# A loop over the middle strips, the depthwise taps moved by half a strip, and one copy fewer per transform step

## The chip, the cores and the metric

The kernel runs on one core of a Trainium2 chip. The metric is the device time of one execution in microseconds (us); lower is better. Three timed executions of the kernel before gave a median of 8605.15 us (8599.92 to 8619.17). The engines are TensorE (PE in the profile, its weight loads PEld), VectorE (DVE), ScalarE (ACT), GpSimd (POOL) and SyncE (SP, which only issues DMAs here). Each engine runs its own instruction stream, in order; streams meet only at semaphores.

## The reference, cut to what matters

Input x is 8 images of 256 channels, 96x96 pixels, fp32. For each image:

```python
freq_norm = (|dct2(x)| - min) / (max + 1e-6)        # over all images: a 96x96 energy map each
noise_mask = sigmoid(1 - local_energy) * noise_global   # one 96x96 map per image
# window attention: windows of 12x12 = 144 tokens, 8 heads of 32 channels
attn = softmax(q @ k.T * SCALE + bias)
out = (attn @ v) @ proj_w.T + proj_b
# 3x3 depthwise convolution of x, times the mask, is added
x_lpe = (conv2d(x, lpe_w, groups=C, pad=1) + lpe_b) * lpe_scale * noise_mask
x_attn_img = out + x_lpe
freq2 = dct2(x_attn_img)
gate = sigmoid(5 * (abs(freq2) - freq2.mean(axis=(2, 3))))
y = conv1x1(x + idct2(freq2 * gate), fr_w)
result = gelu(batchnorm(y))                          # batch norm over all images
```

## The kernel before, in words

**Stages.** First comes the energy map of all images (up to about 830 us; TensorE runs a loop of 15 turns there). Then a loop over the 8 images, written once and taken by every engine as a hardware loop (line 1025 on TensorE, 758 on VectorE, 529 on ScalarE, 410 on GpSimd). One image is three stages: the attention stage (for the second image from about 1754 to 2408 us), the transform stage (two DCTs, gate, inverse DCT; to 2573 us), and the 1x1 convolution (to 2683 us). After the last image comes the batch norm with GELU.

**Attention.** An image is cut into 8 strips of 12 rows. A strip is 4 pairs of windows, which with two head groups make 16 tiles, t = 0 to 15. For each tile TensorE computes scores, transposes the probabilities and multiplies them with v; VectorE adds the bias to the scores (`scores_out`, 3 tiles ahead), copies a part of the transposed probabilities out (`pt_out`, for the tile before) and takes reciprocals (`recip`); ScalarE computes the exponentials (`exps`) and other copies; GpSimd scales by the reciprocal (`normalise`) and gathers windows from the strip in SBUF (`windows`). The projection of a strip's 12 rows follows one strip later, one row in each of the tiles 2 to 7 and 10 to 15 (`row_at`): TensorE's `row` writes a bank of PSUM that the scores of head 3 share, VectorE's `row_masked` (line 818) and `row_added` (line 824) take it out into A. So TensorE's score of head 3 waits for `a_row`, which `row_added` gives. The rows of an image's last strip follow after its tile 15, without other work.

**The depthwise convolution.** 9 taps by 2 channel tiles by 2 halves of a strip (6 rows each) are 36 VectorE instructions per strip (lines 797 and 802, "taps"), 2 or 3 in each tile; `taps_at` says which. They write one of three buffers `lpe`, chosen by (2 * strip + half) modulo 3. TensorE's `row` reads them.

**What sets the order.** It is written out by hand. `each_strip` (line 244) is called by TensorE, VectorE, ScalarE and GpSimd, and writes strip 0, strips 1 to 6 and strip 7 one after the other into the program, so that the strip number is a constant in each; the image number is a register. SP loads strips into two buffers `xs`; a buffer is free when the taps and windows of the strip two earlier are done (`after_strip`).

**The transform stage** works on 64 groups q of 4 channels. TensorE's f1 writes a bank, ScalarE's `b1_out` (lines 611 and 612) copies it to SBUF in two instructions, a matrix of 384 columns and one of 4 (the row sums), and TensorE's f2 multiplies both; VectorE (lines 874 to 881), GpSimd (468) and ScalarE (617) make the gate, TensorE's i1 and ScalarE's `h_out` follow.

## Time and profile before

| what | us |
|---|---|
| median of 3 executions | 8605.15 |
| the profiled execution's own time | 8605.15 |
| its span, first to last instruction | 8603.5 |
| PE busy | 7908.4 (92% of the span) |
| PEld busy | 5925.7 (69%) |
| DVE busy | 5495.0 (64%) |
| ACT busy | 5151.7 (60%) |
| POOL busy | 2689.3 (31%) |
| mean granted TensorE clock, share of full speed | 0.948 |
| share of PE in the chain that ended last | 76% ("issue" 13%, DMA 4%, POOL 3%, DVE 2%, ACT 1%) |

A busy share is an average over stages with different limits. A row of the view by windows gives a stretch, its length, and for each engine the busy time in it with the number of instructions; then the granted TensorE clock, where 1.00 is 2.4 GHz and 0.50 is 1.2 GHz. In a row of the timeline stand the start, the duration, the engine, line and operation, the names written and read, the shapes and the count; idle time of the engine ahead of it and what ended it are in brackets, where there is some. An engine with a q (PEldq, DVEq) is the engine's sequencer, which reads instructions ahead of the engine that executes them.

### The profile page before, as it was taken

The numbers are of one execution on the slowest core, as the hardware profiler recorded it, in microseconds if no ns is written. First come the engines' busy times: TensorE is split into PE (matmuls) and PEld (weight loads), VectorE is DVE, ScalarE is ACT, GpSimd is POOL, SyncE is SP. The second block draws the span as 40 slices with busy tenths as digits, with TensorE's granted clock in tenths as the row PEclk, the third lists the DMA queues.
The fourth block names the chain that finished last, engine by engine and source line by source line (L and its number), as shares of the span: only waits on it lengthen the run. The fifth ranks groups of instructions, "written<-read, shape, count | busy, mean of one in ns | idle before, by whom it ended". The sixth has DMA issues, their size and how long they took to land.

```text
span 8603.5 us, 253997 instructions
## 1 busy us (share of the span) xinstructions
PE 7908.4 (92%) x84778; PEld 5925.7 (69%) x84778; DVE 5495.0 (64%) x20355; ACT 5151.7 (60%) x17088; POOL 2689.3 (31%) x3673
## 2 busy tenths in 40 slices
PE   9998999999999999899999999999989999999920
PEld 8996676867676767667686767667766777676820
DVE  4454887468845886488746884588548874788410
ACT  5554776467744776377646774577537763776434
POOL 1120443234421443144313442244314431444200
PEclk9998999999989999999999999999889999999965
DMA  7652000210002000200020001200020002000189
GB/s 122 108 93 58 15 22 23 67 37 15 15 21 90 15 22 16 89 22 15 22 85 19 22 9 43 69 22 15 16 89 22 16 21 89 15 22 9 39 345 408
DMA packets 386831, 486.08 MB, mean 56 GB/s; under 512 B 249616, under 2 KB 352528, under 8 KB 369296
## 3 DMA queue, kind: packets, MB, share of 16 engines
q1 hardware_dynamic: 369488, 393.67, 15.9%
q0 software_dynamic: 16192, 77.49, 2.3%
q8 instruction: 670, 10.98, 0.5%
q14 instruction: 481, 3.94, 0.2%
HBM read 319.45 MB, written 151.66 MB: 55 GB/s over the span
## 4 chain that ended last, share of the span: by engine, by line
PE 76%; issue 13%; DMA 4%; POOL 3%; DVE 2%; ACT 1%; POOLq 1%; SPq 0%; DVEq 0%; ACTq 0%
PE ps L951 66%; PE ps L1089 5%; POOL work L468 3%; DMA AH<-y_scratch 2%; PE ps L1134 2%; PE ps L1086 2%; DMA out<-AH 1%; PE ps L1087 1%; POOLq L465 0%; ACT work L557 0%; DVE work L769 0%; DVE work L802 0%; DVE work L818 0%; ACT AH L660 0%; SPq L283 0%
## 5 line engine op out<-in xcount | busy, mean ns | idle before, releaser
L557 ACT ACTIVATE work<-work 128x144 f32<-128x144 f32 x5120 | 2042.9, 403 | 0.9
L951 PE MATMUL ps<-work 32*32 32x144 f32 (+3 forms) x32902 | 1709.3, 300 | 92.1 <-issue 44.3
L769 DVE CUSTOM_DVE_ANT_0 work<-ps,negbias 128x144 f32<-128x144 f32 x5120 | 1247.1, 302 | 616.3 <-issue 419.8
L802 DVE SCALAR_TENSOR_TENSOR work<-xs,lw,work 128x570 f32<-128x570 f32 (+1 forms) x2048 | 1591.6, 813 | 0.0
L951 PEld LDWEIGHTS ps<-work 32*32 32x32 f32 (+2 forms) x32902 | 967.9, 127 | 686.8 <-issue 560.2
L951 PE MATMUL ps<-work,wqkv 128*128 128x288 f32 x4096 | 1297.5, 441 | 107.1 <-POOL work L449 88.3
L434 POOL TENSOR_TENSOR work<-work 128x80 f32<-128x80 f32 x1024 | 468.9, 458 | 2907.5 <-DVE work L776 2907.5
L437 POOL TENSOR_TENSOR work<-work 128x640 f32<-128x640 f32 x1024 | 1286.6, 1256 | 0.0
L951 PEld LDWEIGHTS ps<-work,wqkv 128*128 128x128 f32 x4096 | 723.0, 194 | 391.5 <-issue 50.4
L557 ACT ACTIVATION_READ_ACCUMULATOR work<-work 128x1 f32 x5120 | 971.6, 190 | 0.0
L951 PE MATMUL ps<-dct,AH 96*96 96x97 f32 (+1 forms) x7168 | 804.4, 265 | 9.7 <-ACT AH L491 9.2
L951 PE MATMUL ps<-wproj,work 128*96 128x256 f32 x3072 | 793.9, 381 | 0.0
L951 PEld LDWEIGHTS ps<-dct,AH 96*96 96x96 f32 (+1 forms) x7168 | 757.4, 181 | 13.0 <-ACT AH L491 11.8
L565 ACT ACTIVATE work<-ps 128x512 f32<-128x512 f32 x1024 | 611.4, 597 | 227.6 <-PE ps L1089 204.9
L468 POOL TENSOR_TENSOR work<-work 96x384 f32<-96x384 f32 x512 | 422.1, 824 | 972.2 <-DVE work L875 972.2
L951 PE MATMUL ps<-inv,work 96*96 96x96 f32 (+1 forms) x5632 | 688.0, 267 | 13.9 <-DVE work L881 8.7
L951 PE MATMUL ps<-wqkv,work 128*32 128x64 f32 (+1 forms) x6144 | 660.1, 285 | 4.5 <-ACT work L551 4.5
L951 PEld LDWEIGHTS ps<-inv,work 96*96 96x96 f32 (+1 forms) x5632 | 617.7, 179 | 64.7 <-DVE work L881 11.3
L951 PE MATMUL ps<-AH,work 128*128 128x384 f32 (+2 forms) x2188 | 615.7, 518 | 7.8 <-DVE work L728 4.7
L1089 PE MATMUL ps<-eye,work 128*128 128x128 f32 x4096 | 615.8, 273 | 0.0
L642 ACT ACTIVATE AH<-ps 128x768 f32<-128x768 f32 x192 | 155.7, 811 | 726.5 <-PE ps L951 726.5
L951 PEld LDWEIGHTS ps<-wqkv,work 128*32 128x32 f32 (+1 forms) x6144 | 441.2, 138 | 178.4 <-issue 91.0
(128 smaller groups left out, 11807.0 us busy)
## 6 DMA issues: line engine op xcount, KB each, us to landing
work<-in_x SPq DMA_DIRECT2D x128, 576.0 KB, 5.4
xs<-in_x SPq DMA_DIRECT2D x64, 1152.0 KB, 5.3
AH<-in_x SPq DMA_DIRECT2D x192, 384.0 KB, 3.4
y_scratch<-AH SPq DMA_DIRECT2D x192, 384.0 KB, 2.6
AH<-y_scratch SPq DMA_DIRECT2D x64, 1152.0 KB, 23.6
out<-AH POOLq DMA_DIRECT2D x64, 1152.0 KB, 17.3
xs<-in_x SPq DMA_DIRECT2D x112, 96.0 KB, 5.0
bias_scratch<-in_rpb_rev POOLq DMA_DIRECT2D x144, 4.5 KB, 2.2
```

The lines of the kernel that those rows point to most:

```text
L434: g.tensor_tensor(rest[t % 4][:, :, 16 * v:16 * v + 16], sp[t % 4][:, :, 0:L - 128], rden[t % 4].unsqueeze(2).broadcast_to([128, LC, L - 1 ...
L437: g.tensor_tensor(sp[t % 4][:, :, L - 128:L], sp[t % 4][:, :, L - 128:L], rden[t % 4].unsqueeze(2).broadcast_to([128, LC, 128]), ALU.mult) ...
L468: g.tensor_tensor(tg[par][0:96], tg[par][0:96], msb[par][0:96].unsqueeze(2).broadcast_to([96, 4, 96]), ALU.subtract).then_inc(S["tg_ready" ...
L557: o = act.activation(sp[t % 4][:, c, :], sp[t % 4][:, c, :], ACT.Exp, scale=-1.0, bias=mn[t % 4][:, c:c + 1], accum_out=den[t % 4][:, c:c ...
L565: act.activation(pt[t % 2][:, 0:HG, 0:128], psT, ACT.Copy).then_inc(S["pt_a"], 1)
L642: act.activation(ys[par], ps[:, 4 + 2 * par:6 + 2 * par, 0:384], ACT.Copy).then_inc(S["y_ready"], 1)
L769: v.tensor_tensor_reduce(out=sp[t % 4][:, c, :], in0=psS[c], in1=negbias[:, t % 2, c, :], scale=1.0, scalar=BIG, op0=ALU.add, op1=ALU.min, ...
L802: v.scalar_tensor_tensor(dst[:, ct, :, w0:w1], xs[par][:, ct, y0 + dy:y0 + dy + HS, w0 + dx - 1:w1 + dx - 1], lw[:, ct, tap:tap + 1], dst[ ...
L951: return nc.tensor.matmul(o, l, r, start=start, stop=stop)
L1086: nc.tensor.transpose(psTL, sp[t % 4][:, HG, L - 128:L], eye[:])
L1089: last = nc.tensor.transpose(psT[:, j, :], sp[t % 4][:, j, L - 128:L], eye[:])
L1134: nc.tensor.transpose(ps[0:96, bank, C + 128 * ct:C + 128 * ct + 128], src[:, ct, r % HS, :], eye[:])
```

## The change

1. `each_strip` puts strips 1 to 6 into a hardware loop of 3 turns of 2 strips each. This is in the streams of TensorE, VectorE, ScalarE and GpSimd. The strip number becomes a register there.
2. The taps move by half a strip: tiles 0 to 7 now do the second half of the strip before, tiles 8 to 15 the first half of this one. Strip 0 has none in tiles 0 to 7. Strip 7 has 54: the second half of strip 6 in tiles 0 to 7, its own first half in tiles 8 to 12, its own second half in tiles 13 to 15. `lpe` has two buffers; the last half of an image goes to `lpe_end`, which shares its place with the window buffer `xwin`, and waits for the last `piece` that reads it.
3. `rowt`, between `row_masked` and `row_added`, has two buffers, and `row_masked` no longer waits for `a_row`.
4. `b1_out` copies 4 x 97 columns in one instruction; f2 reads them with a stride of 97.
5. The places in the work area are dealt out in another order, and it is 128 columns smaller.

```diff
         def each_strip(eng, strip):
 
             strip(0, 0, head=True)
-            for s in range(1, NS - 1):
-                strip(s, s % 2)
+            with eng.Fori(0, NS // 2 - 1) as i:
+                strip(i * 2 + 1, 1)
+                strip(i * 2 + 2, 0)
             strip(NS - 1, 1, last=True)
...
-        def taps_at(t):
-
-            half, i = t // 8, t % 8
-            return [(half, k) for k in range(18 * i // 8, 18 * (i + 1) // 8)]
+        def taps_at(t, head, last):
+
+            share = lambda i, n: list(range(18 * i // n, 18 * (i + 1) // n))
+            if t < 8:
+                return [] if head else [(1, k) for k in share(t, 8)]
+            if not last:
+                return [(0, k) for k in share(t - 8, 8)]
+            return [(0, k) for k in share(t - 8, 5)] if t < 13 else [(1, k) for k in share(t - 13, 3)]
...
                     def lpe_step(half, k):
 
-                        dst = lpe[(2 * s + half) % 3]
+                        m, side = (n, par) if half == 0 or last_half else (n - 1, 1 - par)
+                        dst = lpe_end if last_half else lpe[half]
                         ct, tap = k % 2, taps_order[k // 2]
...
+                        if k == 0 and last_half:
+                            v.wait_ge(S["piece"], (n * NP + NP) * NPC)
...
-                        v.wait_ge(S["lpe_step"], n * 36 + (18 * half + k - 1))
+                        v.wait_ge(S["lpe_step"], m * 36 + (18 * half + k - 1))
...
-                    def row_masked(m, r, bank, ends=False):
+                    def row_masked(m, r, bank):
 
                         v.wait_ge(S["row_ps"], m * WS + r + 1)
-                        if not ends or r:
-                            v.wait_ge(S["a_row"], m * WS + r + (0 if ends else 1))
...
-                        v.scalar_tensor_tensor(rows_at(r, ends)[0:96], ps[0:96, bank, C:2 * C], mrow[0:96, r:r + 1], pb[:],
+                        v.scalar_tensor_tensor(rowt[r % 2][0:96], ps[0:96, bank, C:2 * C], mrow[0:96, r:r + 1], pb[:],
                                                ALU.mult, ALU.add).then_inc(S["row_mask"], 1)
...
-                        steps = taps_at(t)
+                        steps = taps_at(t, head, last)
+                        last_half = last and t >= 13
...
                 def b1_out(q, par):
                     act.wait_ge(S["f1"], b * NCH + q + 1)
-                    f1 = ps[0:96, par, 0:388].rearrange("p (c l) -> p c l", l=97)
-                    act.activation(b1[par][0:96, 0:384].rearrange("p (c l) -> p c l", l=96), f1[:, :, 0:96], ACT.Copy)
-                    act.activation(b1[par][0:96, 384:388], f1[:, :, 96:97].rearrange("p c l -> p (c l)"),
+                    act.activation(b1[par][0:96], ps[0:96, par, 0:388].rearrange("p (c l) -> p c l", l=97),
                                    ACT.Copy).then_inc(S["b1_ready"], 1)
...
-                    mmul(ps[0:96, 2 + q % 2, 0:384], dct[:, 0:96], b1[q % 2][0:96, 0:384])
-                    mmul(ps[0:96, 2 + q % 2, 384:388], meanm[:], b1[q % 2][0:96, 384:388]).then_inc(S["f2"], 1)
+                    mmul(ps[0:96, 2 + q % 2, 0:384], dct[:, 0:96], b1[q % 2][0:96, :, 0:96])
+                    mmul(ps[0:96, 2 + q % 2, 384:388], meanm[:], b1[q % 2][0:96, :, 96]).then_inc(S["f2"], 1)
```

The instruction streams show what this does to the order at three places. The first is TensorE at the end of a strip pair, between the last tile of a strip and the scores of the next strip; before:

```order
L951 MATMUL ps<-eye,work 32x16 x4
L951 MATMUL ps<-work 32x144 x8
L951 MATMUL ps<-work 128x144 x3
L1074 ISA
L951 MATMUL ps<-work 128x144 [waits a_row]
L1034 ISA
L951 MATMUL ps<-work,wqkv 128x288 [waits piece_out]
```

And of the change, where line 250 is the end of the new loop:

```order
L952 MATMUL ps<-eye,work 32x16 x4
L952 MATMUL ps<-work 32x144 x8
L250 REGISTER_ALU
L250 COMPARE_AND_BRANCH
L952 MATMUL ps<-work 128x144 x3
L1075 ISA
L952 MATMUL ps<-work 128x144 [waits a_row]
```

A branch stands between the last matmuls of one strip (32x144) and the first scores of the next (128x144); VectorE, ScalarE and GpSimd have one at the same place of their streams. The second place is VectorE at one row of a middle strip (the masked row from ps to work, the sum from ps and work to A, which is in AH); before:

```order
L802 SCALAR_TENSOR_TENSOR work<-xs0,lw,work 128x6x95 [waits lpe_step]
L813 REGISTER_ALU
L818 SCALAR_TENSOR_TENSOR work<-ps,work,pb 96x256 [waits a_row,row_ps]
L824 TENSOR_TENSOR AH<-ps,work 96x256 [waits row_mask]
L776 RECIPROCAL work<-work 128x5 [waits exp_done]
L800 REGISTER_ALU
L802 SCALAR_TENSOR_TENSOR work<-xs0,lw,work 128x6x95 [waits lpe_step]
```

And of the change, in the loop:

```order
L807 SCALAR_TENSOR_TENSOR work<-xs0,lw,work 128x6x95 [waits lpe_step]
L814 REGISTER_ALU
L817 SCALAR_TENSOR_TENSOR work<-ps,work,pb 96x256 [waits row_ps]
L823 ISA [waits row_mask]
L823 TENSOR_TENSOR AH<-ps,work 96x256
L778 RECIPROCAL work<-work 128x5 [waits exp_done]
L805 REGISTER_ALU
```

The row's address in A now comes from a register, so an instruction of the sequencer stands ahead of the sum, and the wait for `row_mask` has moved from the sum to it. There are 24 such in the loop's body, one for each row of its two strips. The third place is VectorE in the last strip of an image, tile 13; before:

```order
L802 SCALAR_TENSOR_TENSOR work<-xs1,lw,work 128x6x95 [waits lpe_step]
L813 REGISTER_ALU
L818 SCALAR_TENSOR_TENSOR work<-ps,work,pb 96x256 [waits a_row,row_ps]
L824 TENSOR_TENSOR AH<-ps,work 96x256 [waits row_mask]
L776 RECIPROCAL work<-work 128x5 [waits exp_done]
L782 COPY work<-ps 128x4x16 [waits av,prest]
```

And of the change:

```order
L817 SCALAR_TENSOR_TENSOR work<-ps,work,pb 96x256 [waits row_ps]
L823 TENSOR_TENSOR AH<-ps,work 96x256 [waits row_mask]
L778 RECIPROCAL work<-work 128x5 [waits exp_done]
L805 REGISTER_ALU
L807 SCALAR_TENSOR_TENSOR work<-xs1,lw,work 128x6x95 [waits lpe_step]
L805 REGISTER_ALU
L807 SCALAR_TENSOR_TENSOR work<-xs1,lw,work 128x6x95 [waits lpe_step]
L805 REGISTER_ALU
L807 SCALAR_TENSOR_TENSOR work<-xs1,lw,work 128x576 [waits lpe_step]
L805 REGISTER_ALU
L807 SCALAR_TENSOR_TENSOR work<-xs1,lw,work 128x576 [waits lpe_step]
L784 COPY work<-ps 128x4x16 [waits av,prest]
```

Before, the tile has two taps, both ahead of the row, and its `pt_out` copy (L782) follows the reciprocal. Now it has six: two ahead of the row and four between the reciprocal and the next `pt_out` copy (L784 there).

## Rows read from the trace of the kernel before

**Rows 1.** Windows of image 2: strip 0, strip 6, last strip's tiles, transform stage.

```profile
1785.09:1851.23 66.14, 64.67 (x880) 44.03 (x881) 50.51 (x233) 55.03 (x214) 31.00 (x44) 0.97 0.01 2
2240.42:2318.23 77.81, 77.16 (x969) 54.47 (x968) 64.41 (x270) 56.65 (x216) 32.79 (x45) 1.00 0.06 20
...
2357.14:2370.02 12.88, 12.56 (x177) 8.60 (x175) 9.46 (x43) 9.60 (x36) 4.66 (x7) 1.00 0.01 1
2370.02:2386.10 16.08, 12.53 (x165) 7.99 (x161) 14.37 (x49) 8.76 (x35) 8.79 (x8) 1.00 0.01 3
...
2451.00:2541.00 90.00, 90.00 (x816) 77.26 (x816) 44.59 (x123) 58.29 (x161) 33.50 (x41) 1.00 0.01 1
```

**Rows 2.** Timeline of a middle strip: weight loads of the scores.

```profile
2174.97 0.31 PEld L951 LDWEIGHTS ps<-work 32*128 32x128 f32 x8 [0.23 <-issue]
2179.40 0.50 PEld L951 LDWEIGHTS ps<-work 32*128 32x128 f32 x8 [0.23 <-issue]
```

**Rows 3.** Timeline of a middle strip: VectorE at rows.

```profile
2173.15 0.48 DVE L818 SCALAR_TENSOR_TENSOR work<-ps,work,pb 96x256 f32<-96x256 f32 x1 [0.47 <-PE ps L951]
2173.66 0.59 DVE L824 TENSOR_TENSOR AH<-ps,work 96x256 f32<-96x256 f32 x1
...
2178.95 0.60 DVE L824 TENSOR_TENSOR AH<-ps,work 96x256 f32<-96x256 f32 x1
```

**Rows 4.** Lines 1025 and 997, whole span: ns min/median/max, first and last start.

```profile
L1025 PEldq COMPARE_BRANCH  x8: 82/3497/3933, 1750.0 to 8238.2; - x8
...
L997 PEldq COMPARE_BRANCH  x15: 76/208/247, 108.7 to 783.8; - x15
```

**Rows 5.** Lines 1025, 758 and 529 from 1749 to 1760 us, one row each.

```profile
L1025 PEldq COMPARE_BRANCH  x1: 3875/3875/3875, 1750.0 to 1750.0; - x1
...
L758 DVEq FUSED_REGOPS  x1: 81/81/81, 1753.9 to 1753.9; - x1
...
L529 ACTq FUSED_REGOPS  x1: 59/59/59, 1752.7 to 1752.7; - x1
```

**Rows 6.** Chain from 85 to 140 us: a turn of the energy loop.

```profile
89.10 47.66 PE ps L951 x493
```

**Rows 7.** Lines 1074 and 829 at a boundary of two strips.

```profile
L1074 PEldq FUSED_REGOPS  x1: 37/37/37, 2160.2 to 2160.2; - x1
...
L829 DVEq FUSED_REGOPS  x1: 64/64/64, 2160.5 to 2160.5; - x1
L829 DVE COPY work<-mask x1: 293/293/293, 2161.6 to 2161.6; 96x12 f32 x1
```

**Rows 8.** Timeline at the same boundary: TensorE's first scores.

```profile
2160.82 0.50 PEld L951 LDWEIGHTS ps<-work 32*128 32x128 f32 x8 [0.23 <-issue]
```

**Rows 9.** Timeline of VectorE in the last strip, tiles 12 to 15.

```profile
2374.58 0.21 DVE L782 COPY work<-ps 128x64 f32<-128x64 f32 x1
...
2382.40 1.52 DVE L802 SCALAR_TENSOR_TENSOR work<-xs,lw,work 128x570 f32<-128x570 f32 x2
2384.59 0.48 DVE L818 SCALAR_TENSOR_TENSOR work<-ps,work,pb 96x256 f32<-96x256 f32 x1 [0.66 <-PE ps L951]
...
2389.72 0.22 DVE L782 COPY work<-ps 128x64 f32<-128x64 f32 x1
```

**Rows 10.** Windows with the clock at half: after tile 15, before the 1x1 convolution.

```profile
2392.80:2396.20 3.40, 3.40 (x12) 2.42 (x11) 1.67 (x4) 0.00 (x0) 0.00 (x0) 0.53 0.00 0
2573.70:2583.90 10.20, 10.20 (x36) 8.16 (x36) 1.92 (x2) 0.00 (x0) 0.00 (x0) 0.51 0.15 39
```

**Rows 11.** Groups by line, whole span: ScalarE's small copy.

```profile
L612 ACT ACTIVATE work<-ps 96x4 f32<-96x4 f32 x512 | 82.0, 160 | 0.0
```

**Rows 12.** Timeline of a middle strip: strip load, and the window copies that need it.

```profile
2161.94 0.94 SPq L302 DMA_DIRECT2D xs<-in_x  x2
2209.47 0.80 POOL L422 COPY work<-xs 128x288 f32<-128x288 f32 x2
```

**Rows 13.** Page, DMA issues, last number: median us to landing.

```profile
xs<-in_x SPq DMA_DIRECT2D x64, 1152.0 KB, 5.3
```

64 lines of the change are left out of this document (31 added, 33 removed).

## The prediction

> **What bounds the kernel now.** I read the busy shares first (PE 92% of the span, DVE 64%, ACT 60%, POOL 31%), then the chain that ended last (76% PE), then windows of one image. They agree: nearly everywhere TensorE is the bound. A middle strip of 77.81 us has PE busy for 77.16, and the transform stage has it busy for 90.00 of 90.00 us [rows 1]. In these stretches only what reaches TensorE counts. Work taken off ScalarE or VectorE gains nothing; a stop in TensorE's own stream costs its full length.
>
> Then I looked for the places where TensorE does wait, since there another engine sets the pace. There are two. In a middle strip the eight weight loads of a tile's scores take 0.31 us when nothing holds them and 0.50 us in 6 of the 16 tiles [rows 2]: the score of head 3 waits for `a_row`, and the sum that gives it ended at 2178.95 + 0.60 = 2179.55, inside that group [rows 3]. So in 6 tiles of a strip VectorE's sum is on the path, with no margin. The other place is the end of the last strip, where no scores are left for TensorE: PE is busy 12.53 of 16.08 us and DVE 14.37 [rows 1]. There VectorE's chain of a tile (`pt_out`, taps, row, `pt_out`) sets the time.
>
> The last view is that of the branches. The loop over images costs TensorE's sequencer 3.5 us at the median, up to 3.9 [rows 4]. At the turn at 1750.0 the branch itself took 3.875 us on TensorE; VectorE's next instruction came at 1753.9, ScalarE's at 1752.7 [rows 5]. The energy loop, 47.66 us and 493 matmuls with as many weight loads [rows 6], takes 0.21 us for its branch [rows 4]. What tells the two apart in this trace is the length of the body. A long backward jump costs a long stop, on each engine for itself; a short one costs next to nothing.
>
> **The change, part by part.** Time is counted against the profiled execution, 8605.15 us, which is the median too.
>
> *The loop's branches.* Three turns make two backward jumps per image, 16 in all. The body holds two strips: 2 x (969 + 968) = 3,874 matmuls and weight loads on TensorE, 540 instructions on VectorE and 432 on ScalarE without those of the sequencers [rows 1]. TensorE's is four times the energy loop's 986 and a quarter of an image's, so neither row covers it; the bounds are 0.2 us and 3.9 us. I take the image loop's 3.5, as the longer neighbour, and 0.1 for the instructions around it: 3.6. What hides part of it is that the sequencer reads ahead. At the same place the instruction before head 3's score was read at 2160.2, and the first scores began at 2160.82 [rows 7, 8]; with the three scores that stand between, the lead at the branch is some 0.7 us. Left: 2.9 us. VectorE comes to its branch at 2160.5 and would go on 3.9 later, at 2164.4, with the copy that now starts at 2161.6 [rows 5, 7]: 2.9 late as well. The two stops lie beside each other and are paid once. 16 x 2.9 = **47 us**. The lower bound, with ScalarE's stop of 2.7 for all, is 16 x 1.9 = 30; the upper, with no lead, 16 x 3.9 = 62. Straight entry and exit cost nothing I can see.
>
 I take one such dip for each: **27 us**, from 0 to 82 (10.2 us at half as in the second of rows 10, 5.1 us lost each).
>
> *The row's sum in the loop.* An instruction of the sequencer now waits for `row_mask` ahead of the sum. Now the sum starts at 2173.66, 0.03 after the masked row's end at 2173.15 + 0.48 [rows 3]. A register instruction of this kind takes 0.064 us (line 829) [rows 7], and I assume 0.04 more for handing over the sum after it: some 0.11 us later. Bounds: 0.05 (the engine's queue hides half) and 0.25. In the loop are 48 strips, with 6 tiles each on the path: 288 x 0.11 = **32 us**, from 14 to 72. The other rows have slack. That `row_masked` no longer waits for `a_row` gives nothing: that sum was over a tile earlier. The second `rowt` buffer likewise.
>
> *The taps of the last strip.* A strip's count is the same in the middle, 18 in each half. Strip 0 loses 18, but VectorE is not its bound: PE is busy 64.67 of 66.14 [rows 1], so at most 1.5 us per image is to be had, and I take 0. Strip 7 gains 18, all in tiles 8 to 15. Two taps take 1.52 us with the second's own 0.80 in it, so each takes 0.72 of VectorE's time [rows 9]. Per tile from 8: 3, 4, 3, 4, 4, 6, 6, 6 taps instead of 2, 2, 2, 3, 2, 2, 2, 3. The 5 extra ones of tiles 8 to 11 are 3.6 us; VectorE is idle 12.88 - 9.46 = 3.4 us in most of that stretch [rows 1], of which I count 2.8 as usable: 0.8 is left. From tile 12 on VectorE has no slack but the wait for TensorE's row (0.66 us [rows 9]), and that stays, since `pt_out` releases the row and the extra taps of tiles 13 to 15 come behind it. So all 13 count: 9.4 us on top of the 15.14 us from 2374.58 to 2389.72 [rows 9]. Together 10.2 us per image, 8 x 10.2 = **82 us**. Bounds: 8 x 8.5 if all idle time of tiles 8 to 12 serves, 8 x 13 = 104 if none does.
> TensorE works under half of tiles 13 to 15 then, and its clock may fall earlier or for longer than now; I add 2 us per image, **16 us**, from 0 to 8 x 5 (10.2 us at half).
>
> *At nothing.* `b1_out` saves ScalarE 82.0 us, 512 x 160 ns [rows 11], where PE is busy all the time: 0, and the strided read of 4 x 96 instead of 384 columns I take as equal (TensorE reads strided windows in other stages too); a cost would be a rival of its own, and nothing in the trace points to it. The later free date of `xs`: the load now starts after tile 7, at about 2201 instead of 2161.94 [rows 12]; it lands 5.3 us later [rows 13], about 2208 with its queue, and GpSimd wants it at 2209.47 [rows 12]. Hidden by 1.5 us; were it late, GpSimd's next `normalise` would queue behind it, and TensorE's transposes behind that. GpSimd's own branch lies in idle time (it is busy 32.79 of 77.81 us). `lpe_end` waits for pieces that were done in tile 10. The new places in the work area: 0.
>
> Sum: 47 + 27 + 32 + 82 + 16 = 204. 8605 + 204 = **8809 us**, slower by 2.4%.
>
> **Rivals.**
> A, *the jumps are nearly free*: the body counts as a short one, as in the energy loop. For it: 0.21 us there. Against: four times the length, and the image loop. Then 74 us fall away: 8735.
> B, *VectorE's extra taps in the last strip cost little*: the last rows of the image could overlap them, if TensorE's pace at the end were the bound. For it: PE is nearly full from 2393 on. Against: `pt_out` of tile 15 stands behind all taps, and the rows stand behind it. Then 98 us fall away: 8711.
> C, *the clock pays most*: each stop brings 10.2 us at half instead of 3.4, as in the second of rows 10, and each last strip the same: 55 + 24 more: 8888. Against: in the attention stage the short dip is what the trace shows.
> D, *faster*: the transform stage follows the chain f1, copy, f2 rather than TensorE's own work. With 160 ns off each of 512 steps and nothing else lost, the time would be 8605 - 82 = 8523. It decides for faster only if the branches, the last strip and the row's sum together stay under 82 us. Against: PE busy 90.00 of 90.00.
> E, *the loop brings no stop and VectorE's taps are hidden too*, only 32 us for the sums: 8637. It needs A and B at once.
>
> **How the numbers follow.** My forecast 0.62 (8809; its own range 8750 to 8870), A 0.12, B 0.08, C 0.12, D 0.02, E 0.04. Within 0.2% (17 us, about what a measurement of this kernel can tell from no change) lies none of them but the edges of E and D: 0.02. Faster 0.02, slower 0.96. The range for 8 in 10 reaches to A below and C above: 8720 to 8890.
>
> **What would show it.** A compare-and-branch of some 3.5 us on TensorE at the new loop's end, 16 times, with a gap of about 3 us in its matmuls; a pair of strips in the loop then takes 155.7 + 3 + the clock's part. The first and the last turn apart, a middle strip of 77.8 us grows by 6 x 0.11 = 0.7 us. The time from strip 7's tile 12 to its last `pt_out` grows from 15.1 to 24.5 us, with PE waiting for line 786. If the branch takes 0.2 us, A holds; if the tail does not grow, B. The transform stage keeps its 2.2 us per step (816 matmuls at 20 a step in 90 us [rows 1]); if it shrinks, D.

## The result, and the profile after

The changed kernel took 8896.67 us (median of 4 runs, 8878.31 to 8919.15), against 8611.13 (4 runs, 8599.92 to 8619.17): a ratio of 1.0334, 95% interval 1.0304 to 1.0364. It is slower by 3.3%, where 2.4% was predicted, and 7 us beyond the upper end of the range.

The head of its page, to be read against the busy shares quoted in the prediction:

```profile
span 8899.5 us, 253693 instructions
PE 8087.5 (91%) x84778; PEld 6050.9 (68%) x84778; DVE 5500.7 (62%) x20355; ACT 5125.3 (58%) x16576; POOL 2717.2 (31%) x3673
```

TensorE executes as many instructions as before, but is busy for 8087.5 us instead of 7908.4. The same matmuls took longer: the mean granted clock of the run is 0.929, it was 0.948. So of the 296 us between the two spans (8899.5 and 8603.5) some 179 are TensorE working more slowly, and 117 are gaps.

To see where, I cut both traces at the same instructions: the first transposes of a strip (line 1086 before, 1087 after), those of the last strip's tile 15, and the first and last of VectorE's small copies in the transform stage (line 874 before, 875 after). Such a sum is of one profiled execution, which is not always the median one. Sums over the 8 images (7 for the last row), us:

| stretch | before | after | difference | at half clock, before / after |
|---|---|---|---|---|
| strip 0 | 521.0 | 519.2 | -1.8 | (in the next row) |
| strips 1 to 6 | 3736.4 | 3854.3 | +117.9 | 10 / 91 |
| last strip, tiles 0 to 15 | 543.0 | 630.4 | +87.4 | 0 / 83 |
| tile 15 and the rows | 193.2 | 238.4 | +45.2 | 20 / 96 |
| transform stage | 1184.9 | 1237.9 | +53.0 | 144 / 261 |
| to the next image | 1077.0 | 1071.6 | -5.4 | 280 / 291 |

The differences add up to 296.3 us. The transform stage's row was the surprise: the change touches nothing in that stage but `b1_out`. The windows of image 3, first before, then after, show the last four stretches (us, then the busy time of PE, PEld, DVE, ACT and POOL, PEclk, DMA):

```profile
3255.51:3323.39 67.88, 63.67 (x822) 43.85 (x820) 56.16 (x228) 46.69 (x177) 29.86 (x36) 1.00 0.01 2
3323.39:3346.39 23.00, 19.66 (x148) 14.41 (x149) 16.08 (x34) 2.66 (x8) 0.00 (x0) 1.00 0.06 15
3346.39:3489.78 143.39, 141.22 (x1238) 120.12 (x1238) 68.15 (x189) 90.94 (x249) 51.94 (x63) 0.98 0.07 23
3489.78:3642.36 152.58, 131.45 (x713) 95.15 (x712) 55.65 (x128) 32.41 (x67) 6.96 (x18) 0.89 0.39 122
```

```profile
3333.03:3411.64 78.61, 66.67 (x822) 45.82 (x820) 66.31 (x243) 46.68 (x177) 35.23 (x36) 0.95 0.01 2
3411.64:3441.86 30.22, 25.28 (x147) 17.72 (x148) 18.40 (x37) 2.54 (x6) 0.00 (x0) 0.78 0.06 15
3441.86:3600.89 159.03, 158.31 (x1238) 133.61 (x1239) 68.14 (x188) 87.52 (x187) 51.87 (x63) 0.86 0.06 20
3600.89:3754.97 154.08, 134.56 (x712) 97.27 (x712) 54.48 (x126) 32.51 (x67) 7.02 (x19) 0.86 0.38 121
```

In the last strip the counts of PE are equal and VectorE has 10 us more to do; the strip is 10.7 us longer. In the transform stage the counts on PE and DVE are equal too and PE is busy nearly all the time in both (141.22 of 143.39 us and 158.31 of 159.03); PEclk differs, 0.98 and 0.86. It differs among the images of one kernel as well: before, image 2 took 157.06 us there at a clock of 0.88. A single image would have told nothing, hence the sums.

**The jump.** All instructions of the loop's end in the changed kernel (line 250; ns min/median/max, first and last start), then those of one jump in image 3:

```profile
L250 PEldq COMPARE_BRANCH  x24: 82/3656/3927, 1084.9 to 8146.9; - x24
...
L250 POOLq COMPARE_BRANCH  x1: 45/45/45, 3001.5 to 3001.5; - x1
L250 POOLq FUSED_REGOPS  x1: 146/146/146, 3001.8 to 3001.8; - x1
...
L250 ACTq COMPARE_BRANCH  x1: 45/45/45, 3004.4 to 3004.4; - x1
L250 PEldq COMPARE_BRANCH  x1: 3646/3646/3646, 3005.9 to 3005.9; - x1
L250 DVEq COMPARE_BRANCH  x1: 68/68/68, 3006.3 to 3006.3; - x1
L250 ACTq FUSED_REGOPS  x1: 151/151/151, 3007.1 to 3007.1; - x1
L250 DVEq FUSED_REGOPS  x1: 204/204/204, 3009.6 to 3009.6; - x1
```

This answers to the image loop's row of [rows 4, 5]. On TensorE the branch itself lasts 3.65 us at this jump. The 24 branches of the first row are 8 that fall through at the loop's end, in 82 to 83 ns, and the 16 that jump back, in 3.51 to 3.93 us. On VectorE and ScalarE it is recorded as short, but the next instruction comes 3.3 and 2.7 us later; on GpSimd it comes 0.3 us later. What TensorE loses is in the timeline behind that jump (start, us, idle before in brackets):

```profile
3007.25 0.41 ACT L561 ACTIVATE work<-work 128x144 f32<-128x144 f32 x1 [2.30 <-issue]
3009.68 0.73 PE L952 MATMUL ps<-work 32*128 32x144 f32 x8 [3.22 <-issue]
3009.93 0.17 DVE L828 COPY work<-mask 96x12 f32 x1 [2.58 <-issue]
```

and in the list of TensorE's waits over the whole run (total us, times, longest), where the same group before had 44.3 us in 136 times:

```profile
PE ps L952 <- issue: 97.6, 152, 3.5
PE ps L1087 <- DVE work L786: 84.2, 32, 3.7
```

16 gaps more, 53.3 us, so 3.3 us each. The second row is the last strip: TensorE waits there for `pt_out`, 84.2 us where it was 25.1 before.

**The row's sum.** VectorE and TensorE in a middle strip after:

```profile
2940.33 0.48 DVE L817 SCALAR_TENSOR_TENSOR work<-ps,work,pb 96x256 f32<-96x256 f32 x1 [0.49 <-PE ps L952]
2940.95 0.60 DVE L823 TENSOR_TENSOR AH<-ps,work 96x256 f32 x1
...
2946.59 0.61 PEld L952 LDWEIGHTS ps<-work 32*128 32x128 f32 x8 [0.23 <-issue]
```

The sum starts 0.14 us after the masked row's end (it was 0.03 in [rows 3]), and the held group of weight loads takes 0.61 us (it was 0.50 in [rows 2]). The added 0.11 us reaches TensorE undiminished.

### The profile page after: what moved, and what is told of

It is laid out like the page before. It is cut to its first block, busy times and chain, and to the rows that moved or that the text cites. A ratio compares the mean times of both kernels' runs of the same rounds, so it can differ in the third digit from the quotient of the medians.

```text
span 8899.5 us, 253693 instructions
## 1 busy us (share of the span) xinstructions
PE 8087.5 (91%) x84778; PEld 6050.9 (68%) x84778; DVE 5500.7 (62%) x20355; ACT 5125.3 (58%) x16576; POOL 2717.2 (31%) x3673
## 4 chain that ended last, share of the span: by engine, by line
PE 75%; issue 15%; DMA 4%; POOL 3%; DVE 2%; ACT 1%; POOLq 1%; SPq 0%; DVEq 0%; ACTq 0%
PE ps L952 65%; PE ps L1090 5%; POOL work L472 3%; DMA AH<-y_scratch 2%; PE ps L1135 2%; PE ps L1087 2%; DMA out<-AH 1%; PE ps L1088 1%; DVE work L807 1%; POOLq L469 0%; DVE work L771 0%; DVE work L817 0%; ACT AH L662 0%; ACT work L561 0%; DVE work L679 0%
## 5 line engine op out<-in xcount | busy, mean ns | idle before, releaser
L952 PE MATMUL ps<-work 32*32 32x144 f32 (+3 forms) x32902 | 1754.7, 302 | 159.8 <-issue 97.6
L952 PEld LDWEIGHTS ps<-work 32*32 32x32 f32 (+2 forms) x32902 | 999.8, 127 | 770.7 <-issue 643.6
L952 PE MATMUL ps<-work,wqkv 128*128 128x288 f32 x4096 | 1325.8, 448 | 101.6 <-POOL work L453 83.7
L441 POOL TENSOR_TENSOR work<-work 128x640 f32<-128x640 f32 x1024 | 1310.2, 1279 | 0.0
L952 PE MATMUL ps<-dct,AH 96*96 96x97 f32 (+1 forms) x7168 | 823.0, 269 | 9.7 <-ACT AH L495 9.2
L952 PE MATMUL ps<-wproj,work 128*96 128x256 f32 x3072 | 824.6, 393 | 0.0
L952 PEld LDWEIGHTS ps<-dct,AH 96*96 96x96 f32 (+1 forms) x7168 | 775.8, 185 | 13.0 <-ACT AH L495 11.8
```

The costliest lines, as they stand in the source:

```text
L441: g.tensor_tensor(sp[t % 4][:, :, L - 128:L], sp[t % 4][:, :, L - 128:L], rden[t % 4].unsqueeze(2).broadcast_to([128, LC, 128]), ALU.mult) ...
L952: return nc.tensor.matmul(o, l, r, start=start, stop=stop)
```

## The experiments

Medians of the kernel before, measured beside these runs, were 8589.74 to 8609.63 us; each ratio is against the runs on the same chip. "Sum" is a row of the table above, made in the same way for the run named.

**1. The strips written out again.** In the changed kernel:

```
-            with eng.Fori(0, NS // 2 - 1) as i:
-                strip(i * 2 + 1, 1)
-                strip(i * 2 + 2, 0)
+            for s in range(1, NS - 1):
+                strip(s, s % 2)
```

> The changed kernel with strips 1 to 6 written out again, everything else of the change kept. My account of the 296 us between the two profiles: 90 us at the 16 backward jumps (50 of stops, 40 of half clock behind them), 32 us at the row sums in the loop, 130 us in the last strip and its rows, 53 us in the transform stage behind it, -6 elsewhere. By it this kernel takes 8897 - 90 - 32 = 8775 us, a middle strip 77.8 us again, and TensorE's clock is not at half inside strips 1 to 6. Rival 1, the jumps bring nothing and the tail carries all: 8897. Rival 2, the clock behind the tail falls because the jumps have already disturbed it: then the transform stage recovers too, and the kernel takes about 8720.

Measured: 8757.53 us, ratio 1.0189 (1.0153 to 1.0225). Strips 1 to 6 are back at a sum of 3736.6 us (before: 3736.4), last strip and rows stay at 632.2 and 238.4. So the loop costs the 118 us of its row, and what the last strip and its rows cost more is there without a loop. The transform stage has 1210.0 us, 28 less than in the changed kernel and 25 above before; the time is 18 us under the expected 8775. Whether the loop had a part in the stage's 28 us is not shown: run 5, with the loop, has the same 1210.5 us.

**2. The loop on TensorE alone, and on the three others alone.** `LOOPED` is a new test in `each_strip`; engines outside it get the strips written out.

```
+            if LOOPED(eng):
                 with eng.Fori(0, NS // 2 - 1) as i:
...
+            else:
+                for s in range(1, NS - 1):
+                    strip(s, s % 2)
```

> The changed kernel with the loop over strips 1 to 6 on TensorE alone; the other three engines have the strips written out. e1_unrolled told the loop's whole price: 8897 - 8758 = 139 us, of which 6 x 8 x 0.67 = 32 are the row sums (e5_row_register shows them at 0.66 us a strip). Theory: TensorE's 16 stops are paid whole, and the others' stops lie beside them. Then only the row sums go: 8897 - 32 = 8865. Rival: the stops of the engines add up in part, each waiting for the next: then this one takes clearly less, about 8820.

> The changed kernel with the loop on VectorE, ScalarE and GpSimd, and the strips written out on TensorE. By my sum VectorE alone would be 2.9 us late at each jump too, so the time would be as with all four looping: 8897, with strips of about 83 us at the jumps. Rival: their queues hold enough work ahead that TensorE hardly notices; then only the row sums are left on top of e1_unrolled: 8758 + 32 = 8790.

Measured: 8860.98 us (ratio 1.0307, 1.0281 to 1.0334) with TensorE's loop, 8873.91 (1.0317, 1.0288 to 1.0346) with the others' loop. Strips 1 to 6 have sums of 3819.8 and 3815.8 us, 83.4 and 79.4 above before; of the second, 31 are the row's sum (run 3), which the first does not have. So TensorE's jumps alone cost 83 us, the others' alone 48, and both together 118 less 31, which is 87: the stops lie beside each other, and TensorE's is the longer. In the second kernel TensorE waits for VectorE where it would have jumped; its waits (before: 25.1 us in 32 times, all in last strips):

```profile
PE ps L1093 <- DVE work L792: 116.3, 48, 3.7
```

Against the changed kernel's 84.2 in 32, that is 16 waits and 32 us more, 2.0 us each, where TensorE's own gap is 3.3. The expectation for this kernel was 23 us too high.

**3. The register address alone.** In the kernel before, `row_added` gets its row number through a register, so the rows land elsewhere in A and the output is not the reference's:

```
+                        if y >= 8:
+                            y = b * -1 + y
```

> The kernel before, with only the row address of the sum in a register (the row is moved down by the image number, so that rows land in other places of A; 88 of 96 rows of an image). The wait for row_mask then stands in a sequencer's instruction ahead of the sum, as in the changed kernel's loop. Theory: each of the 6 sums in a strip that TensorE's score waits for comes 0.11 us later, 0.67 us a strip, some 6.5 such strips per image: 8611 + 35 = 8646 us. Rival: the 0.67 us that a middle strip grew comes from something else in the loop (register operations on other engines, places in SBUF): 8611.

Measured: 8669.43, ratio 1.0096 (1.0079 to 1.0113), 79 us above the kernel before on the same chip (8590.82) where 35 were expected. The strips did as expected, the surplus lies behind them. Strips 1 to 6 have a sum of 3767.6, 31.2 us above before, which is 288 x 0.108. The rest is in the last strip and the rows (+10.7, the address is in a register there as well, unlike in the changed kernel) and, with +12.4, in the transform stage.

**4. Thin taps.** In the changed kernel the 18 taps of the last half work on 1 row of 8 columns (those pixels of the output lack their local part):

```
+                        if last_half:
+                            if tap == 4:
+                                v.tensor_scalar(dst[:, ct, 0:1, 0:8], xs[side][:, ct, y0 + 1:y0 + 2, 0:8], lw[:, ct, 4:5],
...
+                            v.scalar_tensor_tensor(dst[:, ct, 0:1, 0:8], xs[side][:, ct, y0 + dy:y0 + dy + 1, dx:dx + 8],
...
+                            return
```

> The changed kernel with the 18 taps of an image's last half strip (tiles 13 to 15 of strip 7) done on 1 row of 8 columns each instead of 6 rows of 96, semaphores unchanged; the other pixels of that half are left out. My theory: these taps keep VectorE busy while TensorE waits, and the half clock in the last rows and in the transform stage follows from that waiting. Then nearly all of the 183 us of the last strip, its rows and the transform stage go, but the 5 extra taps of tiles 8 to 12 stay: 8897 - 165 = 8732 us (8710 to 8750), with the transform stages at 143 us and not 155. Rival: the transform stage is slower for its own reasons (one copy, strided read, other places in SBUF): its 53 us stay and the kernel takes 8785.

Measured: 8813.43, ratio 1.0257 (1.0207 to 1.0308). My expectation missed by 81 us, on the side of the rival and beyond it. Image 3, last strip, rows and transform stage:

```profile
3317.27:3391.89 74.62, 66.66 (x822) 45.66 (x820) 61.99 (x244) 46.77 (x177) 30.02 (x36) 0.95 0.01 2
3391.89:3414.65 22.76, 19.61 (x148) 14.41 (x149) 14.72 (x36) 2.54 (x6) 0.00 (x0) 1.00 0.06 17
3414.65:3567.56 152.91, 150.80 (x1238) 127.77 (x1238) 68.13 (x188) 87.31 (x187) 51.81 (x63) 0.91 0.06 21
```

The rows are as short as before (22.8 us), but the strip still has 6.7 us more than before and a clock of 0.95, though VectorE has only 6 us more to do, and the transform stage is slow as well. That was the first sign that clock is missing in my sum.

**5. The copy for the transform.** `b1_out` in two copies again and read contiguously, in the changed kernel:

```
-                    act.activation(b1[par][0:96], ps[0:96, par, 0:388].rearrange("p (c l) -> p c l", l=97),
+                    act.activation(flat[0:96, 0:384].rearrange("p (c l) -> p c l", l=96), f1[:, :, 0:96], ACT.Copy)
+                    act.activation(flat[0:96, 384:388], f1[:, :, 96:97].rearrange("p c l -> p (c l)"),
                                    ACT.Copy).then_inc(S["b1_ready"], 1)
...
-                    mmul(ps[0:96, 2 + q % 2, 0:384], dct[:, 0:96], b1[q % 2][0:96, :, 0:96])
+                    mmul(ps[0:96, 2 + q % 2, 0:384], dct[:, 0:96], b1[q % 2].rearrange("p c l -> p (c l)")[0:96, 0:384])
...
```

> The changed kernel with the transform stage's copy in two instructions and the contiguous read again, as before the change. Theory: that stage is TensorE's at 2.219 us a step in both kernels, so the time stays: 8897, within 15 us. Rival: the strided read or the single copy is what made the transform stage 53 us slower: 8844.

Measured: 8884.39, ratio 1.0357 (1.0314 to 1.0400), the same as the changed kernel within the intervals, and within the 15 us expected. At full clock a step of the transform stage takes 2.219 us here, in the changed kernel and in the kernel before. The stage's sum is 1210.5 us here, 27 less than in the changed kernel, with 202 us at half clock instead of 261. So at full clock neither ScalarE's time nor the strided read costs anything; run 8 says the same of the whole stage. The 53 us are clock, and that part varies from one profile to the next.

**6. Covering TensorE's waits.** The changed kernel with matmuls that nobody reads where TensorE waits in the last strip:

```
+                    def filler(m, calls):
+                        pe.wait_ge(S["piece_out"], (m + 1) * NP * NPC)
+                        for _ in range(calls):
+                            mmul(ps[:, psM, 0:2 * L], wqkv[:, 0, 0:128], wqkv[:, 0, 0:2 * L])
...
+                        if last and t >= 11:
+                            filler(n, 1 if t == 11 else 2 if t == 12 else 4)
                         transposes(t)
...
                     if last:
+                        filler(n, 4)
                         before_attend(NT - 1)
```

> The changed kernel with matmuls nobody reads, put on TensorE where it waits in the last strip: 1 call ahead of tile 11's transposes, 2 in tile 12, 4 each in tiles 13 to 15 and 4 behind tile 15 (0.62 us a call at full clock). Theory: the 8 to 13 us at half clock in the last strip and the 10 to 13 us in its rows follow from TensorE's idle time there. With the idle time filled the clock stays up, tiles 13 to 15 take 6.4 us each, and 16 tiles 78 us instead of 78.5 to 79.3 with the rows behind them 24 instead of 29.8: 8897 - 50 = 8847, and if the transform stage's half clock has the same origin, 8800. Rival: the clock falls for another reason; then nothing is won and the filler, at half clock 1.2 us a call, costs up to 5 us a tile: 8900 to 8980.

Measured: 8793.59, ratio 1.0235 (1.0207 to 1.0264): more work on the busiest engine, and about 100 us less. Image 3:

```profile
3302.56:3378.58 76.02, 71.64 (x852) 49.20 (x850) 66.36 (x243) 46.79 (x177) 35.24 (x36) 1.00 0.01 2
3378.58:3405.28 26.70, 23.31 (x156) 16.90 (x157) 18.38 (x36) 2.54 (x6) 0.00 (x0) 0.94 0.05 13
3405.28:3547.00 141.72, 139.61 (x1238) 118.92 (x1238) 68.14 (x188) 87.41 (x187) 51.93 (x63) 0.99 0.07 23
```

Last strip and rows sum to 607.4 + 210.8 = 818.2 us, with no half clock in the strips and 22 us of it in the rows (before: 0 and 20). That is 82.0 above before, which I put down to the taps (some 3 us of it may be the added matmuls' own, as in run 7), and 50.6 us less than in the changed kernel, which is what the clock cost there, less what the added matmuls take. The stretch that the prediction named, from the `pt_out` copy in tile 12 to the last one, takes 24.6 us here in image 2 (24.5 predicted, 15.1 before), and 28.5 in the changed kernel. I took from this run, too quickly, that the transform stage's clock was set by the last strip as well: it took 141.7 us in six of eight images.

**7. The same cover in three other kernels.** The kernel before with the same function (1 call in tile 11, 2 in tiles 12 to 15, 4 behind), then with 36 more unread matmuls behind the image's last z group; the thin taps with run 6's; and run 1 with run 6's.

> The kernel before, with matmuls that nobody reads put on TensorE where it waits in the last strip of an image (1 ahead of the transposes of tile 11, 2 ahead of those of tiles 12 to 15, 4 behind tile 15, of about 0.3 us each; it waits 0.6 to 1.4 us there). Theory (the half clock in the transform stage is the answer to TensorE's waits at the end of the attention stage, in this kernel too): the transform stage takes 141.7 us in every image, in place of 141.7 to 157 (148 in the mean), the strips stay at 67.9, so about -50 us: 8540 (8525 to 8560). Rival (the half clock there comes from the transform stage's own waits): the strip is a little longer by the added matmuls and the stage stays: 8590 to 8605.

> As the run before, and 36 more unread matmuls behind the last z group of an image, where TensorE waits 11.9 us for GpSimd's window (L449) and then runs 27 to 37 us at half clock. Theory (those waits cost the clock of the attention stage's start): the start of images 1 to 7 goes at full clock and gives back some 14 us each, 95 us in all on top of the run before: 8445 (8430 to 8480). Rival (the start is set by ScalarE's and GpSimd's steps, or its own waits halve the clock anyway): as the run before, 8540, or some us above it.

> The changed kernel with the taps of the last half cut to 1 row by 8 columns (those pixels of the output miss their local part) and with the unread matmuls in the last strip. It tells apart why thin taps alone left the last strip 7.4 us longer than before: by my theory that was half clock and nothing else. Then the last strip takes 69 to 70 us (67.9 before, 0.7 for the row's sum, the rest for the thin taps' own 0.22 us each), the stretch from its last tile to the transform stage 24, the transform stage 141.7: 8794 - 52 - 22 = 8720 (8705 to 8735). Rival (the count of instructions on VectorE, not their size, lengthens the strip): the last strip stays at 74 and more, 8755 to 8775.

> The changed kernel with strips 1 to 6 written out and the unread matmuls in the last strip. If the loop's cost (jumps, their half clock and the row's sum: 122 us) and the last strip's clock are independent, what is left over before is the taps of the last strip alone, 8 x 10 = 82 us less some 50 that the transform stage gains by full clock: 8635 (8620 to 8665). Rival (the two share a cost, since TensorE's clock couples them): 8670 to 8700.

Measured: 8623.15, ratio 1.0012 (0.9992 to 1.0033); 8654.40, ratio 1.0054 (1.0033 to 1.0075); 8786.70, ratio 1.0218 (1.0183 to 1.0253); 8682.68, ratio 1.0092 (1.0061 to 1.0123). All four times missed the expected ranges on the side of their rivals, the first three beyond what the rival had. One reason is common to them: in every one of these kernels the last strip has no half clock at all, and the transform stage still has 111 to 147 us of it. In the first of them, images 2 and 3, stage alone:

```profile
2418.84:2575.05 156.21, 154.04 (x1238) 130.29 (x1238) 68.14 (x189) 90.94 (x249) 51.94 (x63) 0.89 0.06 21
3354.79:3494.99 140.20, 138.03 (x1238) 117.70 (x1238) 68.15 (x189) 90.94 (x249) 51.94 (x63) 1.00 0.07 24
```

The two last strips ahead of them are alike (68.48 and 68.47 us, clock 1.00). In the thin-tap kernel the last strip came to 584.5 us, not to the 69 to 70 of an image that I had expected but 73.1; the four unread matmuls per tile are themselves a load there, so that run does not say how long thin taps take. With equal cover the full-size taps cost 818.2 - 584.5 - 189.1 = 44.6 us more than the thin ones; the rest of the 82 us (the 7 extra taps of tiles 8 to 12, what a thin tap still takes) no run splits. The unrolled one came out at a time that its rival had named, but its sums are against that rival: last strip and rows have 607.5 and 207.0, nearly as run 6 with the loop, and strips 1 to 6 have 3736.7, as before. Loop and last strip do not share a cost; the transform stage, with 111 us at half, is what was not regained.

The second kernel says something else. Behind the image's last z group TensorE waits 11.9 us for GpSimd's window; covered, the stretch to the next image becomes

```profile
2562.80:2718.09 155.29, 146.69 (x785) 108.36 (x784) 55.42 (x128) 32.52 (x67) 6.72 (x17) 0.93 0.38 120
```

a clock of 0.93, where the kernel before has 0.86 in the same stretch of image 2, and 155.29 us, where that has 155.29. Over the run the half clock there is 137 us, against 304 in the first kernel of this run and 280 before, and the sum of the stretches is 1086.2 us, against 1087.7 and 1077.0. So full clock gained nothing that shows in this place: the start of the attention stage goes at the pace of other engines. (The median of this second kernel is 31 us above the first's, but its profiled execution was its fastest, 8618.87 us; where the 31 us arise is not shown.)

**8. Unread matmuls at the transform stage's own first waits.** TensorE waits 1.2 us for the sum of the last row, in all 8 images of the kernel before, and 1.66 us ahead of the third `f2`, in 5 of them. 3 unread matmuls follow the one wait, 5 stand where the other was:

```
                 each_strip(pe, strip)
+                for _ in range(3):
+                    mmul(ps[:, psM, 0:2 * L], wqkv[:, 0, 0:128], wqkv[:, 0, 0:2 * L])
...
                 for q in range(NCH):
                     if q + 2 < NCH:
                         f1(q + 2)
+                    if q == 1:
+                        spare(5)
```

> The kernel before, with unread matmuls of 0.28 us at the transform stage's own first waits of TensorE: 3 where it waits 1.2 us for the last row, 5 ahead of the third f2, where it waits 1.66 us. Theory (the half clock of the transform stage starts from these waits): the stage is at full clock in every image, 140.2 to 141.8 us in place of 148 in the mean, so -50 to -60 us: 8545 (8530 to 8560). Rival (it is decided by what came before, or falls wherever TensorE waits later in the stage): 8595 to 8610, the stage still varies from 140 to 157.

> The changed kernel with the same 8 matmuls at the start of the transform stage; the last strip is as it is. Theory (the stage's clock comes from its own first waits, the end of the attention stage only adds to it): the stage goes from 154.8 to 142 us an image, 100 us less: 8795 (8780 to 8815). Rival (the half clock of the last strip and rows is carried into the stage whatever stands at its start): at most half of that: 8850 to 8890.

> The kernel before with both: the unread matmuls in the last strip and the 8 at the start of the transform stage. If the stage's clock needs both waits covered: 8545 to 8555, faster than with the stage's alone by more than 5 us; if the stage's own first waits decide alone, 5 us slower than that run, by the 5 us that the last strip's matmuls cost; if neither decides, 8600 to 8620.

Measured: 8554.51, ratio 0.9945 (0.9925 to 0.9965), in the kernel before; 8801.00, ratio 1.0229 (1.0202 to 1.0256), in the changed one; 8562.40, ratio 0.9950 (0.9931 to 0.9969), with the last strip's cover too. The first and second came within their expected ranges; the third is 8 us slower than the first, where 5 were expected if the stage's own start decides alone. TensorE at the start of image 3's stage, before and then with the matmuls (a call is two instructions):

```profile
3343.43 0.33 PE L951 MATMUL ps<-eye 128*96 128x1 f32 x2 [1.19 <-DVE AH L824]
...
3350.26 0.86 PE L951 MATMUL ps<-work,dct 96*96 96x384 f32 x2 [1.66 <-DVE work L881]
```

```profile
3325.94 1.72 PE L951 MATMUL ps<-wqkv 128*128 128x288 f32 x6 [1.19 <-DVE AH L824]
...
3332.43 2.62 PE L951 MATMUL ps<-wqkv 128*128 128x288 f32 x10
```

The expectations had both waits covered. In fact the wait for the last row stands at the very end of `each_strip`, so the 3 matmuls come behind it and it stays at 1.19 us in every image; only the one ahead of `f2` is gone. Image 3 of the changed kernel with them:

```profile
3312.92:3391.55 78.63, 66.72 (x821) 45.84 (x820) 66.36 (x243) 46.68 (x177) 35.26 (x36) 0.95 0.01 2
3391.55:3422.82 31.27, 26.29 (x154) 18.67 (x155) 18.38 (x36) 2.54 (x6) 0.00 (x0) 0.81 0.04 11
3422.82:3563.61 140.79, 140.28 (x1248) 119.52 (x1248) 68.15 (x189) 87.41 (x187) 51.94 (x63) 1.00 0.07 24
```

The last strip and rows run at 0.95 and 0.81 as in the changed kernel, and the stage behind them at 1.00: 140.8 us in all eight images, in all three kernels. (The stretch of the rows is 1.2 us an image longer than in the changed kernel, with the three matmuls in it.) So the low clock of the end of the attention stage is not carried over where these matmuls stand. In every kernel without them, the half clock of an image's transform stage is a single stretch or none. It begins either 0.9 to 2.3 us ahead of the stage's first small copy, behind the wait for the last row, or 3.8 to 5.5 us after that copy, at the wait ahead of the third `f2` (which ends 3.9 us after it in image 3 before), and it lasts 3.4 to 44.4 us. That, with run 8, places its start at the stage's own first waits, in the kernel before too, where the matmuls take 58.5 us off the stage and make the first kernel here that is faster than both (by 0.55% of the kernel before). How much each of the two groups does was not tried, and since the 3 do not shorten their wait, why the clock stays up behind it is open.

**9. Room for the row.** In the kernel before, the second tap of a tile with a row put behind the row, so that VectorE's sum comes earlier:

```
-                        for half, k in steps[:2]:
+                        for half, k in steps[:1 if r is not None else 2]:
...
-                        for half, k in steps[2:]:
+                        for half, k in steps[1 if r is not None else 2:]:
```

> The kernel before, with one tap instead of two ahead of the row in each tile that has one. In 6 of 16 tiles TensorE's score waits 0.19 us for the row's sum, 1.1 us a strip. A tap takes 0.72 us, so the sum comes earlier than it is wanted, unless VectorE then waits for TensorE's row. Theory: a middle strip falls from 77.8 to 76.7 us: 8 x 7 x 1.1 = 60 us less than 8591 to 8611, about 8545. Rival: the tap that now stands behind the row delays the next pt_out in the tiles of three taps, whose margin is 0.5 us, and TensorE's transposes wait for it instead: 8610 to 8650.

Measured: 8723.89, ratio 1.0146 (1.0115 to 1.0177), a gain of 0.5% expected and a loss of 1.5% found, more than the rival's 8610 to 8650. Waits of the kernel (total, times, longest); before they were 135.4 in 254 and 25.1 in 32:

```profile
DVE work L818 <- PE ps L951: 619.3, 688, 4.1
...
PE ps L1086 <- DVE work L784: 94.5, 240, 1.5
```

and one row tile of its timeline:

```profile
2873.57 0.48 DVE L818 SCALAR_TENSOR_TENSOR work<-ps,work,pb 96x256 f32<-96x256 f32 x1 [0.82 <-PE ps L951]
2874.09 0.59 DVE L824 TENSOR_TENSOR AH<-ps,work 96x256 f32<-96x256 f32 x1
2874.54 0.16 DVE L776 RECIPROCAL work<-work 128x5 f32<-128x5 f32 x1
2874.62 0.77 DVE L802 SCALAR_TENSOR_TENSOR work<-xs,lw,work 128x570 f32<-128x570 f32 x1
2875.30 0.22 DVE L782 COPY work<-ps 128x64 f32<-128x64 f32 x1
```

VectorE comes too early and idles 0.82 us for TensorE's row; the tap that filled this time now stands ahead of `pt_out` (L782), and TensorE's transposes wait for that: 69 us of waits more, of the 120 us between the two profiles. The rest I have not placed. The tap had been in the right place.

## Why the prediction was wrong, point by point

Two steps failed, and both are TensorE's clock: the term for the clock of the last strip, put at 16 us, measured 51; and the transform stage, put at nothing because a window of it had full clock, is 53 us longer in the profiles. The other terms held within 7 us each.

- **The jumps' stop**: 47 us predicted, 53 measured (3.3 us of gap instead of 2.9). To go by the row of the long loop rather than the short one was right, as were the overlap of the engines' stops (run 2) and the order of their lengths. The Trainium skill, "Advanced Engine Details and Errata", section "Control Flow Timing", has the compare-and-branch at about 108 ns. The trace has it at 82 to 83 ns on TensorE where it falls through and at 68 and 45 ns on VectorE and ScalarE; where it jumps back, the stop stands behind it on these two and inside it on TensorE, at 3.51 to 3.93 us. Rival A is out.
- **The clock after a stop**: 27 us predicted. 117.9 less 53 for the gaps and less 31 to 32 for the row's sum leaves 33. Right in kind, slightly small: the prediction had a dip of 3.4 us at each jump, and of the 16 dips 7 were 3.4 us long and 9 were 6.8. Two of them, image 3:

```profile
3010.70:3014.10 3.40, 3.40 (x12) 2.72 (x11) 2.25 (x13) 0.99 (x2) 0.40 (x2) 0.50 0.01 2
3171.10:3177.90 6.80, 6.33 (x22) 4.44 (x22) 3.00 (x16) 1.40 (x4) 1.54 (x2) 0.50 0.03 7
```

- **The row's sum**: 32 us predicted, 31.2 by run 3; 0.11 us for each, as predicted.
- **The taps of the last strip**: 82 us predicted, 82.0 by run 6, of which some 3 may be the added matmuls'. The stretch from tile 12 on came to 24.6 us where 24.5 was predicted, once the clock was out of it. Rival B is out.
- **The clock of the last strip**: here the sum failed. The term was 16 us, 2 us an image, with bounds of 0 and 40; it is 50.6. I saw that TensorE would work under half of tiles 13 to 15 and priced that as one dip. In the trace it is not one dip: 10 us at half clock per image in the tiles and 12 in the rows.
- **The transform stage**: 0 predicted, "keeps its 2.2 us per step". It does at full clock (2.219 us in both), but the stage has 261 us at half instead of 144, and is 53 us longer. This was in no term. The window of the stage in [rows 1] begins at 2451.00, where the clock is 1.00, and I took it for the whole. The stretch just ahead of it, in the same stage of image 2, shows that the stage's clock is not fixed:

```profile
2409.90:2450.80 40.90, 40.64 (x188) 32.71 (x188) 10.49 (x29) 15.41 (x41) 8.24 (x10) 0.50 0.21 72
```

The 53 us are of one pair of profiles. In the other kernels with low clock in the last strip (runs 1, 2, 4 and 5) the stage is 23 to 52 us above before.

- **At nothing**: `b1_out` (run 5) and strip 0 (-1.8) cost or give nothing measurable, and among GpSimd's waits after the change there is none for a strip's load.

The misses are 6 + 6 + 35 + 53 = 100 us, less 1 of the row's sum and 7 by which strip 0 and the stretch between images were shorter: 92, and 204 + 92 = 296. All but 6 of the 100 are TensorE's clock. Rival C, the clock paying most, came nearest to the time (8888), in part by luck: it had 82 us of clock at the jumps (33 measured), 40 at the last strips (51) and none in the transform stage (53).

What stays open: why the half clock that begins at the stage's first waits is longer in the changed kernel. Run 8 shows that nothing is carried over once the matmuls stand there. In the kernels with low clock in the last strip (changed, runs 1, 2, 4, 5) its sum is 202 to 265 us, in those with little or none (before, runs 3, 6, 7, 9) 71 to 171, which speaks for an influence of the last strip; but within one kernel it goes from 0 to 39 us between images with last strips that look alike.

## What to carry to other kernels

Where the busiest engine gets idle time that it did not have, count what it loses in clock as well as the wait, and also in the next stage: here 16 dips and 8 loose strip ends brought 137 us of clock (33 + 51 + 53) on top of 166 us of waits and delays (53 + 31 + 82). Read the clock of a whole stage before taking it as fixed, and ask of each low stretch whether the engine sets the pace there: work that nobody reads, put at a short wait, gave 55 us in one place (run 8) and nothing in another (run 7). A loop with a long body (here 3,874 matmuls and weight loads on TensorE, 540 instructions on VectorE) saves program text and costs TensorE a gap of 3.3 us at each jump back, beside the register addresses that it brings onto the path.

## What the runs showed of the hardware

- The backward jump's stop differs by engine. At the jump shown it is 3.65 us on TensorE, 3.3 on VectorE, 2.7 on ScalarE, 0.3 on GpSimd, whose part of the body is the shortest (two strips, 90 instructions beside those of the sequencer). On VectorE and ScalarE it does not appear in the branch's own duration, only in the distance to the next instruction. The Trainium skill, "Advanced Engine Details and Errata", section "ISA Cache", gives TensorE room for 128 KB of instructions and the other engines 32 KB; by that only GpSimd's part of the body would stay in place, and the trace agrees, with its 0.3 us.
- A microsecond at half clock, where TensorE is the bound, cost about 0.45 us: between the changed kernel and run 6 the transform stage has 190 us less at half and is 85 us shorter.
- GpSimd's small multiplication (line 434, 128x80) has three durations in a middle strip. In run 9's, with no tap, one tap and two taps of VectorE begun beside it:

```profile
2853.64 0.32 POOL L434 TENSOR_TENSOR work<-work 128x80 f32<-128x80 f32 x1 [2.68 <-DVE work L776]
2858.92 0.78 POOL L434 TENSOR_TENSOR work<-work 128x80 f32<-128x80 f32 x1 [2.20 <-DVE work L776]
2864.21 1.51 POOL L434 TENSOR_TENSOR work<-work 128x80 f32<-128x80 f32 x1 [3.30 <-DVE work L776]
```

Its mean is 458 ns before and 782 in run 9. So moving work of VectorE also changed how long GpSimd's took.
